# Attention blocks of a graph network: message sums one block later in the kernel's order, source gathers on both sides of the spreading of maxima

## The chip, the cores and the metric

One core of a Trainium2 chip runs the whole program. The metric is the device time of one execution in microseconds (us), as the median of three. The engines are TensorE (PE in the rows; PEld is its loading of weights), VectorE (DVE), ScalarE (ACT), GpSimd (POOL) and SyncE (SP), whose queue issues the loads of the stage.

## What is computed

Four graph layers follow each other on 6250 nodes with 64 features and 206250 edges: a message layer, a two-step graph convolution, an attention layer, and a second two-step convolution. Each adds its result to x and normalises. The change is in the attention layer alone:

```python
hn = (inputs_node @ W_node).reshape(n, H, D)
he = (inputs_edge @ W_edge).reshape(-1, H, DE)
w_q = jnp.einsum('nhd,hd->nh', hn, attn_query)
w_k = jnp.einsum('nhd,hd->nh', hn, attn_key)
w_e = jnp.einsum('ehd,hd->eh', he, attn_edge)
logits = jax.nn.leaky_relu(w_k[src] + w_q[dst] + w_e, negative_slope=0.01)
seg_max = jax.ops.segment_max(logits, dst, num_segments=n)
ex = jnp.exp(logits - seg_max[dst])
denom = jax.ops.segment_sum(ex, dst, num_segments=n)
attn = ex / denom[dst]
msg = hn[src] * attn[:, :, None]
out = jax.ops.segment_sum(msg, dst, num_segments=n)
```

## The kernel before, in words

**Tiling.** Nodes are cut into 49 blocks of 128 (NB). Edges were sorted earlier into cells, by the block of their destination and of their source. Block n of the attention stage takes the edges whose destinations lie in node block n: 50 tiles (TILES) of 128 edges. Gathers and sums by index are matmuls with matrices of zeros and ones in 8 bits, which an earlier stage wrote to memory and which are loaded again per block: `rt` (source, turned), `dh` (destination) and `dT` (destination, turned), 800 KB each, and `wv` with the edge weights and ids.

**The steps of a block n**, with the engine and the line where its instructions stand:

- `source_rows(n, groups)`, TensorE, L1680: gathers features and key products of the sources. Eight groups (HG: six of 7 tiles, two of 4, two matmuls a tile) go through a ring of three PSUM banks. ScalarE empties them with `keep_sources` (L1761) into HK.
- `weights(n)`, VectorE, L1838: adds the edge part. `turn_keys(n)`, TensorE, L1689: turns it.
- `turn_ids`, TensorE, L1696, `keep_ids`, ScalarE, L1779 and L1780, `fences`, POOL, L1812 to L1821: where segments begin in the sorted edges.
- `segment_max(n)`, VectorE, L1847 to L1853: a scan gives the maximum of each segment at its last edge (VL). `turn_back(n)`, TensorE, L1702: turns it back. `max_parts(n)`, VectorE, L1860 and L1861: splits it in two 16-bit parts.
- `spread_max(n)`, TensorE, L1710: 50 narrow matmuls with dh. `node_max(n)`, VectorE, L1867 to L1875: the maximum of each node, and with it QM.
- `node_to_edge(n)`, TensorE, L1720: the query product, 50 narrow matmuls with dT. `logits(n)`, VectorE, L1883 to L1887. `exponent(n)`, ScalarE, L1765.
- `messages(n, half)`, VectorE, L1893: features times exponentials, in two halves of 25 tiles. `high_part(n, half)`, ScalarE, L1772: their 16-bit high part, a cast. `low_part(n, half)`, VectorE, L1898: the rest, with two operands in SBUF.
- `sum_messages(n)`, TensorE, L1728: 50 matmuls with dh sum the messages by node into PSUM bank 6. `take_sums(n)`, VectorE, L1902: empties that bank.

**Order.** Each engine runs a list written out by hand, in order, and semaphores hold it where an input or a buffer is missing. The lists of the kernel before, for block n:

- TensorE: source_rows(n+1, 0 to 3), turn_back(n), sum_messages(n-2), spread_max(n), turn_ids(n+1), source_rows(n+1, 4 to 7), node_to_edge(n), turn_keys(n+1).
- ScalarE: exponent(n-1), keep_sources(n+1, 0 to 3), high_part(n-1, 0), keep_ids(n+1), high_part(n-1, 1), keep_sources(n+1, 4 to 7).
- VectorE: segment_max(n), messages(n-1, 0), max_parts(n), messages(n-1, 1), take_sums(n-3), low_part(n-1, 0), node_max(n), weights(n+1), low_part(n-1, 1), logits(n).
- POOL: fences(n+1).
- SyncE, one queue: rt(n), after the rows of block n-2; wv(n), after turn_keys(n-3); dh(n), after sum_messages(n-3); dT(n).

sum_messages(n) waits for both low parts of block n and for take_sums(n-1), since there is one bank for the sums. HK, dh and dT have three buffers, MB (the parts of the messages), rt and the keys two.

Of the kernel before, what the change touches and what calls it, by code (L numbers as in the profile page):

```python
# [21 lines left out]
NB = 49  # L22
# [1011 lines left out]
def gnn_kernel(nc, a, out):  # L1034
# [13 lines left out]
    with ctx:  # L1048
# [619 lines left out]
        def pe_attention(pe):  # L1668
# [29 lines left out]
            def turn_back(n):  # L1698
                pe.wait_ge(S("lasts"), n + 1)
                pe.wait_ge(S("ids_kept"), n + 1)  # L1700
                for k in range(HEADS):
                    last = pe.transpose(ps[:, 5, P + k * TILES:P + (k + 1) * TILES], VL[0:TILES, k, :], ident[0:TILES, 0:TILES])  # L1702
                last.then_inc(S("bk"), 1)
# [19 lines left out]
            def sum_messages(n):  # L1723
                pe.wait_ge(S("low_kept"), 2 * n + 2)
                if n >= 1:
                    pe.wait_ge(S("zd"), n)
                for t in range(TILES):
                    last = pe.matmul(ps[:, 6, 0:2 * KW_], dh[n % 3][:, t * P:(t + 1) * P], MB[n % 2][:, t, :, :].rearrange("p a f -> p (a f)"),  # L1728
                                     start=t == 0, stop=t == TILES - 1)
                last.then_inc(S("weighted"), 1)  # L1730
# [4 lines left out]
            source_rows(0, range(8))  # L1735
            turn_keys(0)
            for n in range(NB):
                if n + 1 < NB:
                    source_rows(n + 1, range(0, 4))
                turn_back(n)  # L1740
                if n >= 2:
                    sum_messages(n - 2)
                spread_max(n)
                if n + 1 < NB:
                    turn_ids(n + 1)
                    source_rows(n + 1, range(4, 8))
                node_to_edge(n)
                if n + 1 < NB:
                    turn_keys(n + 1)
            sum_messages(NB - 2)  # L1750
            sum_messages(NB - 1)

        def act_attention(act):
            def keep_sources(n, groups_):
                for j in groups_:
                    r = hk_at(n, j)
                    lo, hi = HG[j]
                    act.wait_ge(S("ring"), r + 1)
                    if n >= 3:
                        act.wait_ge(S("low_kept"), 2 * (n - 2))  # L1760
                    act.copy(HK[n % 3][:, lo:hi, :], ps[:, r % 3, 0:(hi - lo) * KW_].rearrange("p (t f) -> p t f", f=KW_)).then_inc(S("ring_kept"), 1)  # L1761

            def exponent(n):
                act.wait_ge(S("logit"), n + 1)
                act.activation(HK[n % 3][:, :, D:KW_], LQ[:, :, :], ACT.Exp).then_inc(S("exp"), 1)  # L1765

            def high_part(n, half):
                lo, hi = HALVES[half]
                act.wait_ge(S("msg"), 2 * n + half + 1)
                if n >= 2:  # L1770
                    act.wait_ge(S("weighted"), n - 1)
                act.copy(MB[n % 2][:, lo:hi, 0, :], HK[n % 3][:, lo:hi, :]).then_inc(S("high_kept"), 1)  # L1772

            def keep_ids(n):
                act.wait_ge(S("ids"), n + 1)
                if n >= 2:
                    act.wait_ge(S("lasts"), n - 1)
                    act.wait_ge(S("fences"), n - 1)
                act.copy(ext[n % 2][0:TILES, P + 1:P + 2], ps[0:TILES, 5, 0:1])  # L1779
                act.copy(ext[n % 2][0:TILES, 1:P + 1], ps[0:TILES, 5, 0:P]).then_inc(S("ids_kept"), 1)  # L1780

            keep_ids(0)
            keep_sources(0, range(8))
            for n in range(NB):
                if n > 0:
                    exponent(n - 1)
                if n + 1 < NB:
                    keep_sources(n + 1, range(0, 4))
                if n > 0:
                    high_part(n - 1, 0)  # L1790
                if n + 1 < NB:
                    keep_ids(n + 1)
                if n > 0:
                    high_part(n - 1, 1)
                if n + 1 < NB:
                    keep_sources(n + 1, range(4, 8))
            exponent(NB - 1)
            high_part(NB - 1, 0)
            high_part(NB - 1, 1)
# [29 lines left out]
        def dve_attention(dve):  # L1829
# [90 lines left out]
            for n in range(NB):  # L1920
                segment_max(n)
                if n > 0:
                    messages(n - 1, 0)
                max_parts(n)
                if n > 0:
                    messages(n - 1, 1)
                if n > 2:
                    take_sums(n - 3)
                if n > 0:
                    low_part(n - 1, 0)  # L1930
                node_max(n)
                if n + 1 < NB:
                    weights(n + 1)
                if n > 0:
                    low_part(n - 1, 1)
                logits(n)
            for half in range(2):
                messages(NB - 1, half)
            for half in range(2):
                low_part(NB - 1, half)  # L1940
            for n in range(NB - 3, NB):
                take_sums(n)
            dve.wait_ge(S("zd"), NB)
            den = ZD[:, :, D:KW_]
# [560 lines left out]
```

## Time and profile before

| | |
|---|---|
| median of 3 runs | 4378.67 us (4364.08 to 4378.83) |
| the profiled execution | 4378.83 us |
| its span, first to last instruction | 4377.0 us |
| TensorE matmuls busy | 2661.3 us (61%) |
| VectorE busy | 3094.8 us (71%) |
| ScalarE busy | 1779.5 us (41%) |
| granted TensorE clock, mean | 0.801 |

The attention blocks run from about 2798 to 3915 us of the span. Busy times are the sums of the instructions' own times on an engine; the granted clock is a share of 2.4 GHz. An idle stretch of an engine is listed with the instruction whose end released it.

### The profile page before, as it was taken

To read this page: it belongs to the slowest core of one execution; us is meant where nothing else is said; L and a number is where in the kernel's file an instruction comes from. 1 tells how busy PE (TensorE), PEld (TensorE's weight loads), DVE (VectorE), ACT (ScalarE), POOL (GpSimd) and SP (SyncE) were. 2 spreads that over 40 slices of the span, in tenths; PEclk is the share of its full clock that TensorE was granted. 3 is DMA by queue.
4 is the path that set the end of the run, shared out by engine and by line. 5 is a ranking of instruction groups with operands and counts; after the bars stand their busy time and mean duration, and the time that the engine had idled before them with its cause. 6 is when DMAs were issued, how large, how long until landed. Compare 5 with 4: busy or idle time off the path is not lost.

```text
span 4377.0 us, 80939 instructions
## 1 busy us (share of the span) xinstructions
PE 2661.3 (61%) x31311; PEld 2160.5 (49%) x31311; DVE 3094.8 (71%) x5877; ACT 1779.5 (41%) x3279; POOL 1973.2 (45%) x2034
## 2 busy tenths in 40 slices
PE   3555555555555555555556789666666666647693
PEld 2444444454454554444445445555565556534352
DVE  5888888888888887888876312677777777772405
ACT  1466556666566665666655000233333333320000
POOL 4777777777777777777771000111111111100000
PEclk9788888888788888888877899767667677668896
DMA  6565565654656656566445266233332333315551
GB/s 166 172 216 198 177 227 189 225 205 176 225 193 223 207 175 227 186 225 210 143 162 194 117 251 263 84 119 121 121 117 105 117 121 121 120 72 231 210 218 61
DMA packets 224920, 753.81 MB, mean 172 GB/s; under 512 B 68653, under 2 KB 82797, under 8 KB 218264
## 3 DMA queue, kind: packets, MB, share of 16 engines
q1 hardware_dynamic: 171736, 690.67, 43.0%
q0 software_dynamic: 52800, 57.90, 4.4%
q8 instruction: 257, 4.21, 0.4%
q14 instruction: 127, 1.04, 0.1%
HBM read 433.12 MB, written 315.25 MB: 171 GB/s over the span
## 4 chain that ended last, share of the span: by engine, by line
POOL 38%; PE 23%; DVE 19%; issue 14%; ACT 2%; DMA 1%; SPq 1%; POOLq 0%; ACTq 0%; DVEq 0%
POOL cells L2120 38%; PE ps L1394 12%; PE ps L1728 6%; DVE HK L1893 4%; DVE MB L1898 2%; ACT HK L1761 2%; PE ps L1710 1%; DVE SC L1847 1%; DVE SC L1851 1%; SPq L1981 1%; DVE QE L1883 1%; PE ps L1407 1%; PE ps L1286 1%; DMA RB<-cells 1%; DVE LQ L1885 1%
## 5 line engine op out<-in xcount | busy, mean ns | idle before, releaser
L2120 POOL DMA_INDIRECT cells<-rows,idx x1628 | 1764.8, 1084 | 551.7 <-issue 495.0
L2172 PE MATMUL ps<-hot,r_hot 128*128 128x256 fp8e4 x2450 | 445.7, 312 | 965.0 <-DVE hot L2399 938.8
L2275 ACT ACTIVATE TA<-ps 128x1024 fp8e4<-128x1024 f32 (+1 forms) x637 | 634.0, 995 | 847.6 <-PE ps L2172 825.2
L2172 PEld LDWEIGHTS ps<-hot,r_hot 128*128 128x128 fp8e4 x2450 | 212.5, 106 | 1110.4 <-DVE hot L2399 1076.5
L1812 POOL TENSOR_TENSOR step<-ext 50x129 f32<-50x129 f32 x49 | 20.6, 421 | 1338.3 <-ACT ext L1780 1338.3
L2398 DVE TENSOR_TENSOR r_hot<-iota_p,RB 128x512 fp8e4<-128x512 f32 (+1 forms) x637 | 423.0, 664 | 233.8 <-DMA RB<-cells 230.4
L1394 PE MATMUL ps<-AR,T 128*128 128x512 fp8e4 (+1 forms) x2744 | 532.5, 356 | 34.8 <-DVEq L1252 34.8
L2399 DVE TENSOR_TENSOR hot<-iota_p,RB 128x512 fp8e4<-128x512 f32 (+1 forms) x637 | 421.8, 662 | 0.0
L1394 PEld LDWEIGHTS ps<-AR,T 128*128 128x128 f16 x2744 | 270.8, 99 | 287.7 <-DVEq L1252 36.0
L1728 PE MATMUL ps<-MB,dh 128*128 128x136 f16 x2450 | 254.8, 296 | 188.1 <-DVE ZD L1902 188.1
L1680 PE MATMUL ps<-KN,rt 128*128 128x68 f16 x4900 | 247.5, 223 | 188.6 <-DMA rt<-r_turned 129.8
L2281 ACT CAST TD<-ps 128x512 fp8e4<-128x512 f32 (+1 forms) x637 | 361.5, 568 | 0.0
L1728 PEld LDWEIGHTS ps<-MB,dh 128*128 128x128 fp8e4 x2450 | 245.9, 136 | 193.8 <-issue 182.9
L1680 PEld LDWEIGHTS ps<-KN,rt 128*128 128x128 fp8e4 x4900 | 233.9, 118 | 210.7 <-DMA rt<-r_turned 144.9
L2411 DVE SCALAR_TENSOR_TENSOR Y<-mt,Y 128x256 f16<-128x256 f32 (+1 forms) x637 | 262.4, 412 | 83.2 <-ACT Y L2294 82.6
L2406 DVE SCALAR_TENSOR_TENSOR mt<-RB,scale_s,ps 128x256 f32<-128x256 f32 (+1 forms) x637 | 294.4, 462 | 0.0
L2154 PE MATMUL ps<-WE,xT 128*128 128x136 f32 (+1 forms) x1628 | 282.5, 312 | 12.2 <-ACT rows L2260 8.7
L2207 PE MATMUL ps<-Y,hot 128*128 128x129 f16 x2450 | 277.3, 240 | 0.7 <-DVE Y L2411 0.7
L2197 PE MATMUL ps<-G,TA 128*128 128x64 f16 x4900 | 276.4, 203 | 0.2 <-ACT TA L2275 0.2
L2197 PEld LDWEIGHTS ps<-G,TA 128*128 128x128 fp8e4 x4900 | 260.6, 106 | 30.8 <-ACT TA L2275 0.3
L2294 ACT ACTIVATE Y<-mt 128x256 f16<-128x256 f32 (+1 forms) x637 | 273.6, 430 | 0.4 <-DVE mt L2406 0.4
L2183 PE MATMUL ps<-hot 128*128 128x128 fp8e4 x2450 | 269.9, 238 | 0.0
(268 smaller groups left out, 4548.3 us busy)
## 6 DMA issues: line engine op xcount, KB each, us to landing
AR<-adj SPq DMA_DIRECT2D x196, 800.0 KB, 9.8
cells<-empty SPq DMA_DIRECT2D x49, 1750.0 KB
RB<-cells SPq DMA_DIRECT2D x49, 1750.0 KB, 7.7
xe<-edge_attr SPq DMA_DIRECT2D x73, 704.0 KB
d_hots<-hot SPq DMA_DIRECT2D x49, 800.0 KB
r_turned<-TA SPq DMA_DIRECT2D x49, 800.0 KB
adj<-TA SPq DMA_DIRECT2D x49, 800.0 KB
d_turned<-TD SPq DMA_DIRECT2D x49, 800.0 KB
```

Of the source, the lines that this page charges most:

```text
L1394: pe.matmul(ps[:, b0 + h, 0:(m1 - m0) * P].rearrange("p (m n) -> p m n", n=P), T2[:, t, :], AR[:, s0 + m0:s0 + m1, t * P:(t + 1) * P], sta ...
L1680: last = pe.matmul(ps[:, r % 3, (t - lo) * KW_:(t - lo + 1) * KW_], rt[n % 2][:, t * P:(t + 1) * P], KN[:, q, half, :], start=half == 0, s ...
L1728: last = pe.matmul(ps[:, 6, 0:2 * KW_], dh[n % 3][:, t * P:(t + 1) * P], MB[n % 2][:, t, :, :].rearrange("p a f -> p (a f)"), start=t == 0 ...
L2120: g.indirect_dma_start(out=cells, out_offset=bass.IndirectOffsetOnAxis(ap=idx[c % 4][0:m, u:u + 1], axis=0), in_=rows[c % 4][0:m, u, :], i ...
L2154: last = pe.matmul(ps[0:n, 1, v * 136:(v + 1) * 136], xT[:, k, 0:n], WE[:, :], start=True, stop=True)
L2172: last = pe.matmul(ps_ta[:, k, :, :], r_hot[g % 3][:, k, :], ident_and(i % 2, t), start=True, stop=t < NB)
L2197: last = pe.matmul(ps_gat[g % 2][:, k, :], TA[:, i % 2, 0, t * P:(t + 1) * P], G[:, q, half, :], start=half == 0, stop=half == 1)
L2275: act.activation(TA[:, i % 2, :, t0 * P:(t0 + n) * P].rearrange("p k (t n) -> p t k n", n=P), ps_ta[:, 0:n, :, :], ACT.Copy, scale=ONE8, s ...
L2281: act.copy(TD[:, i % 2, t0 * P:(t0 + n) * P], ps_dt[:, 0:n * P], saturate=False).then_inc(S("dt_kept"), 1)
L2398: TT(r_hot[g % 3][:, 0:n, :], at, RB[i % 2][:, t0:t0 + n, D + HEADS].unsqueeze(2).to_broadcast([P, n, P]), ALU.is_equal, saturate=False)
L2399: TT(d_hot[i % 2][:, t0:t0 + n, :], at, RB[i % 2][:, t0:t0 + n, D + HEADS + 1].unsqueeze(2).to_broadcast([P, n, P]), ALU.is_equal, saturat ...
L2406: STT(mt[g % 3][:, 0:n, :], RB[i % 2][:, t0:t0 + n, 0:D], scale_s[:, 0:1], ps_gat[g % 2][:, 0:n, :], ALU.mult, ALU.add).then_inc(S("mixed" ...
```

## The change

The lists of three engines are put in another order; no instruction is added or taken away, and no buffer changes. On TensorE turn_back(n) stands ahead of source_rows(n+1, 0 to 3), so that the two parts of the gather stand around turn_back's follower spread_max(n); the sum is that of block n-1 and stands at the end of block n, behind node_to_edge(n) and turn_keys(n+1). On ScalarE keep_sources(n+1, 4 to 7) stands ahead of high_part(n-1, 1). On VectorE take_sums takes block n-2 in place of n-3.

```diff
@@ pe_attention
             for n in range(NB):
+                turn_back(n)
                 if n + 1 < NB:
                     source_rows(n + 1, range(0, 4))
-                turn_back(n)
-                if n >= 2:
-                    sum_messages(n - 2)
                 spread_max(n)
                 if n + 1 < NB:
                     turn_ids(n + 1)
@@
                 node_to_edge(n)
                 if n + 1 < NB:
                     turn_keys(n + 1)
-            sum_messages(NB - 2)
+                if n >= 1:
+                    sum_messages(n - 1)
             sum_messages(NB - 1)
@@ act_attention
                 if n + 1 < NB:
                     keep_ids(n + 1)
+                    keep_sources(n + 1, range(4, 8))
                 if n > 0:
                     high_part(n - 1, 1)
-                if n + 1 < NB:
-                    keep_sources(n + 1, range(4, 8))
@@ dve_attention
                 if n > 0:
                     messages(n - 1, 1)
-                if n > 2:
-                    take_sums(n - 3)
+                if n > 1:
+                    take_sums(n - 2)
@@
-            for n in range(NB - 3, NB):
+            for n in range(NB - 2, NB):
                 take_sums(n)
```

## Rows read from the trace of the kernel before

**Rows 1.** Waits, 2900 to 3900 us: waiter, releaser, total us, times, longest us.

```profile
DVE c L1867 <- PE ps L1710: 212.7, 44, 5.4
PE ps L1728 <- DVE ZD L1902: 168.9, 44, 4.0
PE ps L1680 <- DMA rt<-r_turned: 120.9, 42, 3.9
```

**Rows 2.** Busy time by stretch: length, PE, PEld, DVE, ACT, POOL, PEclk, DMA share, GB/s.

```profile
3200.00:3500.00 300.00, 187.20 (x3384) 174.64 (x3385) 223.75 (x368) 97.90 (x170) 54.12 (x104) 0.70 0.30 115
```

**Rows 3.** Timeline of TensorE, one block: start, length, instruction, idle time before it and releaser.

```profile
3308.78 3.35 PE L1680 MATMUL ps<-KN,rt 128*128 128x68 f16 x56 [3.18 <-DMA rt<-r_turned]
3312.29 0.67 PE L1702 MATMUL ps<-ident,VL 50*128 50x50 f32 x4 [0.16 <-DVE VL L1853]
3316.76 4.50 PE L1728 MATMUL ps<-MB,dh 128*128 128x136 f16 x50 [3.80 <-DVE ZD L1902]
3321.09 1.41 PE L1710 MATMUL ps<-VB,dh 128*128 128x9 bf16 x50
```

**Rows 4.** Timeline of VectorE in the same block.

```profile
3306.61 1.03 DVE L1883 TENSOR_REDUCE QE<-ps 128x200 f32<-128x400 f32 x2
...
3311.56 0.68 DVE L1853 SCALAR_TENSOR_TENSOR VL<-step,SC 50x512 f32<-50x512 f32 x1
...
3316.32 0.29 DVE L1902 TENSOR_REDUCE ZD<-ps 128x68 f32<-128x136 f32 x1
3316.52 1.92 DVE L1898 TENSOR_TENSOR MB<-HK,MB 128x1700 f16<-128x1700 f32 x1
```

**Rows 5.** Timeline of TensorE: turn_back of blocks 1, 3 and 48.

```profile
2820.92 0.45 PE L1702 MATMUL ps<-ident,VL 50*128 50x50 f32 x4 [1.74 <-DVE VL L1853]
...
2856.07 0.45 PE L1702 MATMUL ps<-ident,VL 50*128 50x50 f32 x4 [0.29 <-DVE VL L1853]
...
3880.43 0.67 PE L1702 MATMUL ps<-ident,VL 50*128 50x50 f32 x4 [6.26 <-DVE VL L1853]
```

**Rows 6.** Timeline of TensorE: the longest sum of messages, and the last one.

```profile
3293.41 5.83 PE L1728 MATMUL ps<-MB,dh 128*128 128x136 f16 x50 [3.73 <-DVE ZD L1902]
...
3911.73 3.12 PE L1728 MATMUL ps<-MB,dh 128*128 128x136 f16 x50 [0.48 <-DVE ZD L1902]
```

**Rows 7.** Timeline: source_rows(1, 0 to 3), and ScalarE's copies of them.

```profile
2804.34 1.95 PE L1680 MATMUL ps<-KN,rt 128*128 128x68 f16 x56
...
2804.99 1.94 ACT L1761 COPY HK<-ps 128x476 f32<-128x476 f32 x4 [1.75 <-PE ps L1680]
```

**Rows 8.** Timeline of ScalarE in the block of rows 3: the fourth copy and the first cast.

```profile
3312.17 0.56 ACT L1761 COPY HK<-ps 128x476 f32<-128x476 f32 x1 [0.24 <-PE ps L1680]
3314.01 1.61 ACT L1772 CAST MB<-HK 128x1700 f16<-128x1700 f32 x1 [1.29 <-DVE HK L1893]
```

**Rows 9.** Busy time by stretch, as rows 2, inside that block.

```profile
3309.00:3312.30 3.30, 3.14 (x57) 2.97 (x54) 3.19 (x9) 2.17 (x5) 0.00 (x0) 0.50 0.00 0
...
3321.00:3323.80 2.80, 2.80 (x92) 2.67 (x89) 1.19 (x4) 1.10 (x3) 0.70 (x2) 1.00 0.57 151
```

**Rows 10.** Timeline of block 2: VectorE's two low parts, POOL's keepn, the next logits.

```profile
2824.94 1.92 DVE L1898 TENSOR_TENSOR MB<-HK,MB 128x1700 f16<-128x1700 f32 x1
...
2829.55 1.48 POOL L1821 TENSOR_SCALAR keepn<-step 50x512 f32<-50x512 f32 x1
2829.60 2.34 DVE L1898 TENSOR_TENSOR MB<-HK,MB 128x1700 f16<-128x1700 f32 x1
...
2831.87 1.04 DVE L1883 TENSOR_REDUCE QE<-ps 128x200 f32<-128x400 f32 x2
```

**Rows 11.** The loads of rt (L1658).

```profile
DMA to landing us min/median/max: 4.2/8.5/9.3
```

**Rows 12.** Timeline of block 48 and the last sum but one.

```profile
3891.58 0.21 DVE L1867 TENSOR_SCALAR c<-ps 128x50 f32<-128x50 f32 x1 [5.00 <-PE ps L1710]
...
3906.27 4.98 PE L1728 MATMUL ps<-MB,dh 128*128 128x136 f16 x50 [10.70 <-DVE ZD L1902]
```

## The prediction, made before the changed kernel ran

> **What bounds the kernel now.** I read the list of waits of 2900 to 3900 us first. It has three that repeat in each of 44 blocks: VectorE waits 4.8 us (212.7/44) for TensorE's spread_max before node_max, TensorE 3.8 us (168.9/44) for take_sums before sum_messages, and 2.9 us (120.9/42) for the load of rt before source_rows [rows 1]. No engine is full: the stage table gives VectorE 224 busy us in 300, TensorE 187, ScalarE 98, at a granted clock of 0.70 [rows 2]. So order sets the time. The timelines of one block show the ring: sum_messages(n-2) starts 0.15 us after take_sums ends, at 3316.76, and runs 4.50 us; spread_max stands behind it in TensorE's queue and ends near 3322.5; VectorE finished low_part(n-1, 0) at 3318.44 and can't go on before that [rows 3, 4]. The inputs of that sum are a block old. It is late only because it waits for a bank that take_sums frees, and that call stands late in VectorE's queue. A block takes (3880.43 - 2856.07)/45 = 22.76 us from turn_back to turn_back [rows 5].
>
> **The change.** Take as zero the start of logits, 3306.61 in that block.
>
> sum_messages(n-1) now goes behind node_to_edge and turn_keys. It needs low_part(n-1, 1), which ends at about 0, and take_sums(n-2), done long before, so it starts at 0.2. Behind it in TensorE's queue wait turn_back(n+1), source_rows(n+2, 0 to 3) and spread_max(n+1). A sum takes 3.12 us at the end of the stage, 4.50 in the block shown and 5.83 at most [rows 3, 5, 6]; it ends at 3.3 to 6.0. turn_back could not begin before segment_max ends, at 3311.56 + 0.68 - 3306.61 = 5.63 [rows 4]. So the sum costs 0 to 0.3 us on that path; its cover is logits and segment_max, and VectorE does messages(n, 0) before it asks for turn_back's result. Without the cover the sum would cost its 3.1 to 5.8 us.
>
> source_rows 0 to 3 now begin after turn_back (0.45 to 0.67 us [rows 3, 5]), at 6.1 to 6.7; they used to run from 3308.78, while VectorE did segment_max [rows 3]. This is the new price. ScalarE empties them, and high_part(n, 0) stands behind those copies in its queue. From the first matmul to the end of the fourth copy it is 2804.99 + 1.94 - 2804.34 = 2.59 us where TensorE had the full clock [rows 7], and 3312.17 + 0.56 - 3308.78 = 3.95 us in the block shown, where the granted clock was 0.50, the 1.2 GHz level [rows 3, 8, 9]. Copies end at 8.7 or 10.65, the cast (1.61 us [rows 8]) at 10.3 or 12.3. VectorE, which has the messages, the maxima's parts and take_sums before it, is ready for low_part(n, 0) at 3316.52 - 3306.61 = 9.91 [rows 4]. So the wait moves there: 0.4 us at full clock, 2.4 us at half. spread_max (1.41 us [rows 3]) ends at 9.6 to 12.1, while low_part runs 1.9 us more, so the wait of 4.8 us is gone.
>
> From low_part(n, 0) to the next logits I take block 2 of the kernel before. It has no sum in it and VectorE runs without a stall: 2831.87 - 2824.94 = 6.93 us, with POOL's fences beside it as they will be now [rows 10]. A block so takes 10.3 + 6.93 = 17.25 us at full clock, 12.3 + 6.93 = 19.2 us at half, and 9.91 + 6.93 = 16.84 us if no cast is waited for.
>
> high_part(n-1, 1) now comes after keep_ids and source copies 4 to 7, which take no longer than copies 0 to 3 (1.94 us [rows 7]; about 0.3 for keep_ids is an estimate). They follow the first cast, so the second is ready near 14.2 or 16.2, and VectorE wants it 4.7 us after the first (2829.60 - 2824.94 [rows 10]), at 15.0 or 17.0. It costs nothing with 0.8 us to spare; if that is gone it costs the lack, up to the cast's 1.6 us.
>
> take_sums(n-2) in place of (n-3) finds its sum 4 us done: nothing. SP's queue: the load of dh(n) waits for sum(n-3), and dT(n), rt(n+1) and wv(n+1) are queued behind it. The sum came so late that rt, which lands 8.5 us after its issue, kept TensorE waiting [rows 1, 11]. Now sum(n-3) ends at the head of block n-1, and rt(n+1) is wanted a block later: over 10 us to spare, nothing. The loads take a DMA share of 0.30 of 22.76 us = 6.8 us [rows 2], which fits in any of the blocks above. The memory areas that a load overwrites are freed by the same waits.
>
> **The clock** decides between 17.25 and 19.2. In the block shown it was 0.50 from 3309.0 on, after TensorE had stood idle 3.18 us, and 1.00 from 3321.0, when it had worked from 3316.76 on [rows 3, 9]. A sum of 4.50 to 5.83 us in place of 3.12 says that the clock is also down at its head, after 3.80 idle us [rows 3, 6]. Before source_rows 0 to 3 TensorE will have worked since node_to_edge (about -3) but for the 0 to 2.3 us between sum and turn_back; one idle stretch of about 3 us stays, ahead of node_to_edge. I expect both levels in turn, as now, and take the middle, 18.2 us.
>
> **Sum.** 45 blocks x (22.76 - 18.2) = 205 us. Ahead of them blocks 1 and 2 took 2856.07 - 2820.92 = 35.2 us [rows 5]; two of 18.2 are 36.4, a loss of 1.2. In block 0 spread_max now stands behind 56 matmuls of 1.95 us [rows 7], part of them beside max_parts: between 0 and 1.95, I take 1.1. A loss of 2.3. Behind them block 48 loses its 5.00 us wait [rows 12], and one of the two last sums (5.46 us from start to start [rows 6, 12]) is done earlier; the last one then runs after 10 idle us and not at full clock, 2 us longer: 8.4 gained. Together 211. The profiled execution took 4378.83 us (span 4377.0), within 0.2 us of the median 4378.67: 4378.8 - 211 = 4168 us. Nothing before or after attention is touched.
>
> **A rule of the skill.** In block 2 low_part takes 2.34 us beside POOL's keepn of 1.48 us, against a usual 1.92 [rows 4, 10]. The Trainium skill (SBUF — State Buffer, "SBUF: two separate sides") says that a VectorE instruction with two SBUF inputs and a GpSimd instruction exclude each other, the later one blocked for the whole of the other. By it such a meeting costs up to 1.48 us and not the 0.42 that the row shows; the sum goes by the row.
>
> **Rivals.**
> - *Full clock.* If the bursts are dense enough, TensorE keeps 2.4 GHz: 17.25 us, 45 x 5.51 + 6 = 254 less, 4125 us. For it: fewer gaps in a shorter block. Against: the clock falls today after gaps of about 3 us, and one such gap stays.
> - *Half clock in the chain.* source_rows always meet 1.2 GHz: 19.2 us, 45 x 3.56 + 6 = 166 less, 4213 us. For it: today those very matmuls run there [rows 9]. Against: they now follow a sum, not an idle stretch.
> - *The port.* fences now start behind the first cast, inside low_part, so keepn meets L1898 in every block. If a meeting costs 1.48 in place of 0.42, 46 blocks pay 1.06 each: 4168 + 49 = 4217 us. Against it: the 2.34 us of rows 10, beside such a keepn. The page named above is the rule behind this case.
> - *No gain.* The ring of waits closes elsewhere at 22.8 us, such as rt landing a block late. It would need a landing of some 20 us against 8.5: 4378 us.
> - *Slower: the sum outgrows its cover.* Past the cover every microsecond goes through turn_back, source_rows, the cast and low_part: the block is the sum + 0.2 + 0.67 + 3.95 + 1.61 + 6.93 = sum + 13.4. Slower than 22.76 from a sum of 9.4 us, 187 ns a matmul. A sum of 10.5 would give 23.9 us and 4378 + 45 us = 4423. For it: it now runs beside VectorE's scan and ScalarE's work; against: 117 ns is the most seen (5.83/50 [rows 6]).
>
> **How the numbers follow.** Forecast (17.7 to 18.7 us a block, 4146 to 4191) 0.50; full clock or better 0.21; half clock 0.16; the port 0.05; no gain 0.04; slower 0.03; 0.01 for a time between 4217 and 4357. This measurement tells about 0.5%, 22 us. Faster 0.93, same 0.04, slower 0.03. The range takes in the first rival's 4125 and reaches near the second's 4213: 4125 to 4213.
>
> **What would show it.** Right: no wait of VectorE at L1867 nor of TensorE for take_sums or rt; a new wait at L1898 for the cast L1772, 0.4 to 2.4 us; sum_messages starting about 0.2 us after L1898; turn_back every 18 us. Wrong: turn_back waiting more than 0.4 us for a sum, weights or the second low_part waiting for ScalarE, L1898 longer than 2.4 us, or blocks of 20 us and more.

## The result, and the profile after

The changed kernel takes **4120.09 us** (median of 4 runs, 4112.81 to 4123.84) against 4373.35 us (median of 4, 4364.08 to 4378.83) for the kernel before in the same comparison: a ratio of **0.9421, 95% interval 0.9397 to 0.9445**. The sign, and the waits that were to go, came out as predicted. The time did not: it lies 48 us under the forecast of 4168 and 5 us under the range's low end of 4125. Times of kernels given below without a range are of a single execution.

The profiled execution took 4112.81 us (span 4110.9), 266.0 less than that of the kernel before. Read as starts of turn_back (L1702 in both kernels) the stage gives:

```profile
2814.06 0.67 PE L1702 MATMUL ps<-ident,VL 50*128 50x50 f32 x4 [5.29 <-DVE VL L1851]
...
2849.88 0.45 PE L1702 MATMUL ps<-ident,VL 50*128 50x50 f32 x4 [1.38 <-DVE VL L1851]
...
3622.74 0.45 PE L1702 MATMUL ps<-ident,VL 50*128 50x50 f32 x4 [0.45 <-DVE VL L1851]
```

These are the calls of blocks 1, 3 and 48 on TensorE's timeline, as in [rows 5]. From the second to the third it is 772.86 us, or 17.17 a block, in place of 22.76: **251.5 us less over 45 blocks**. The stretch from turn_back of block 48 to the last take_sums takes 26.7 us in place of 34.8, 8.1 less. Blocks 0 to 2 cost 2.7 us more. The remaining 8.9 us lie before attention, in code that the change doesn't touch (turn_back of block 0 starts that much earlier), and 0.3 behind it: 251.5 + 8.1 - 2.7 + 8.9 + 0.3 = 266.1, the difference of the two spans. The 8.9 is scatter of one execution, of the size by which executions of one kernel differ (4364 to 4379 before). Most blocks take 17.13 us; the mean is raised by three of them, blocks 6, 24 and 25, with 18.32, 17.35 and 17.87 us.

The waits from 2900 to 3600 us (engine, what waited, on what: sum, count, longest), to be set against [rows 1]. TensorE's lines changed little between the two kernels; VectorE's low_part is now L1896, the cast L1771:

```profile
DVE MB L1896 <- ACT MB L1771: 10.1, 45, 0.8
...
PE ps L1720 <- DVE QM L1873: 117.5, 40, 3.3
```

All three waits of [rows 1] are gone. VectorE waits for the casts and, once, for a source copy: 40 of the 45 waits are ahead of the first low_part, 0.19 us in the usual block, and 5 ahead of the second, up to 0.77 us, in blocks that come back below. TensorE's long wait is now for VectorE's maxima, 117.5/40 = 2.9 us ahead of node_to_edge.

The windows of 3200 to 3500 us and of two parts of one block (window, length, PE, PEld, DVE, ACT and POOL busy, then granted clock, DMA share and GB/s):

```profile
3200.00:3500.00 300.00, 214.34 (x4489) 193.79 (x4490) 287.38 (x493) 121.09 (x224) 100.26 (x144) 0.85 0.40 151
...
3307.60:3310.80 3.20, 2.83 (x25) 2.27 (x23) 3.13 (x5) 0.00 (x0) 0.35 (x1) 0.51 0.02 5
...
3310.80:3314.80 4.00, 2.44 (x39) 2.25 (x37) 3.86 (x10) 0.37 (x1) 0.00 (x0) 1.00 0.21 40
```

VectorE is busy 287.4 of 300 us, against 224 in [rows 2]: it now bounds the stage. The clock rose from 0.70 to 0.85. In this block it stands at 0.51, the 1.2 GHz level, in the window around the head of the sum, and at 1.00, 2.4 GHz, from 3310.8 to 3314.8. TensorE's timeline of that block shows why this matters:

```profile
3306.24 1.43 PE L1720 MATMUL ps<-QM,dT 128*128 128x16 f16 x50 [3.29 <-DVE QM L1873]
...
3308.91 4.00 PE L1728 MATMUL ps<-MB,dh 128*128 128x136 f16 x50 [0.37 <-DVE MB L1896]
...
3314.47 0.45 PE L1702 MATMUL ps<-ident,VL 50*128 50x50 f32 x4 [1.56 <-DVE VL L1851]
3314.85 1.96 PE L1680 MATMUL ps<-KN,rt 128*128 128x68 f16 x56
```

The sum (L1728) starts at low clock behind the idle 3.29 us and takes 4.00 us where at full clock it takes 3.12 [rows 6]. It ends 1.56 us before turn_back can start, and source_rows 0 to 3 (L1680) then take 1.96 us: full clock. VectorE in the same block:

```profile
3308.78 1.04 DVE L1881 TENSOR_REDUCE QE<-ps 128x200 f32<-128x400 f32 x2
...
3318.97 1.93 DVE L1896 TENSOR_TENSOR MB<-HK,MB 128x1700 f16<-128x1700 f32 x1 [0.19 <-ACT MB L1771]
3320.82 0.20 DVE L1865 TENSOR_SCALAR c<-ps 128x50 f32<-128x50 f32 x1
...
3323.65 2.33 DVE L1896 TENSOR_TENSOR MB<-HK,MB 128x1700 f16<-128x1700 f32 x1
3325.90 1.04 DVE L1881 TENSOR_REDUCE QE<-ps 128x200 f32<-128x400 f32 x2
```

node_max (L1865) follows the first low_part at once, where it waited 4.8 us before [rows 1]. From logits to logits it is 3325.90 - 3308.78 = 17.12 us, of which 0.19 is a wait: 16.93 us of VectorE's own work.

### The profile page after: what moved, and what is told of

Its sections match the earlier page's. It is cut to its first block, busy times and chain, and to the rows that moved or that the text cites. A ratio compares the mean times of both kernels' runs of the same rounds, so it can differ in the third digit from the quotient of the medians.

```text
span 4110.9 us, 80939 instructions
## 1 busy us (share of the span) xinstructions
PE 2567.6 (62%) x31311; PEld 2059.3 (50%) x31311; DVE 3075.0 (75%) x5877; ACT 1760.7 (43%) x3279; POOL 2044.9 (50%) x2034
## 3 DMA queue, kind: packets, MB, share of 16 engines
q8 instruction: 257, 4.21, 0.4%
q14 instruction: 127, 1.04, 0.1%
## 4 chain that ended last, share of the span: by engine, by line
POOL 42%; DVE 19%; PE 18%; issue 15%; ACT 3%; SPq 1%; DMA 1%; POOLq 0%; DVEq 0%; ACTq 0%
POOL cells L2118 42%; PE ps L1394 13%; DVE MB L1896 4%; ACT MB L1771 2%; DVE SC L1845 1%; SPq L1979 1%; DVE SC L1849 1%; PE ps L1680 1%; DVE QE L1881 1%; PE ps L1407 1%; ACT HK L1760 1%; PE ps L1286 1%; DVE VL L1851 1%; DVE LQ L1883 1%; DVE m L1869 1%
## 5 line engine op out<-in xcount | busy, mean ns | idle before, releaser
L1810 POOL TENSOR_TENSOR step<-ext 50x129 f32<-50x129 f32 x49 | 92.1, 1881 | 1007.5 <-ACT ext L1779 1007.5
L1394 PE MATMUL ps<-AR,T 128*128 128x512 fp8e4 (+1 forms) x2744 | 532.3, 356 | 34.8 <-DVEq L1252 34.8
L1423 ACT COPY OT<-ps 128x896 f32<-128x896 f32 x28 | 25.4, 906 | 599.4 <-PE ps L1397 599.4
L1760 ACT COPY HK<-ps 128x476 f32<-128x476 f32 (+1 forms) x392 | 175.5, 528 | 212.2 <-PE ps L1680 211.5
L1728 PE MATMUL ps<-MB,dh 128*128 128x136 f16 x2450 | 232.7, 281 | 22.4 <-DVE MB L1896 17.7
L1728 PEld LDWEIGHTS ps<-MB,dh 128*128 128x128 fp8e4 x2450 | 223.9, 129 | 44.3 <-DVE MB L1896 44.3
```

The costliest lines, as they stand in the source:

```text
L1394: pe.matmul(ps[:, b0 + h, 0:(m1 - m0) * P].rearrange("p (m n) -> p m n", n=P), T2[:, t, :], AR[:, s0 + m0:s0 + m1, t * P:(t + 1) * P], sta ...
```

## Which part of the change pays

In the new order the sum of a block is issued earlier than before: sum_messages(n-1) at the end of block n, where it stood in the middle of block n+1. "One block later" in the title is the block whose sum the list names. Two theories. **A**: the place of the sum did it; the order of turn_back and source_rows, and ScalarE's order, add nothing to that or cost a little. **B**: the sum's move needs the others beside it. The first kernel is the one before with the sum and take_sums moved and nothing else:

```diff
                 turn_back(n)
-                if n >= 2:
-                    sum_messages(n - 2)
                 spread_max(n)
...
                     turn_keys(n + 1)
-            sum_messages(NB - 2)
+                if n >= 1:
+                    sum_messages(n - 1)
             sum_messages(NB - 1)
...
-                if n > 2:
-                    take_sums(n - 3)
+                if n > 1:
+                    take_sums(n - 2)
...
```

> The kernel before with the message sum alone moved: sum_messages(n-1) behind node_to_edge and turn_keys, take_sums(n-2). source_rows(n+1, 0 to 3) stay ahead of turn_back(n), and ScalarE's order stays. Theory A, the late sum was the whole cost and the other two edits bring nothing: VectorE becomes the engine that is always busy, a block takes 16.9 to 17.2 us and the kernel about 4120 us, 0.942 of before. Since source_rows then starts right behind the sum (about 4.3 to 6 us after the start of logits), the copies end before the messages are ready and no cast is waited for, so it may even be 0.2 us a block shorter than the changed kernel. Theory B, the gathers must stand around spread_max for the gain: turn_back waits for the sum and for 56 matmuls (2 to 3.4 us), VectorE waits 1 us or more for its result, a block takes over 18 us and the kernel over 4160 us.

Measured: 4101.36 us (4094.65 to 4114.35), ratio 0.9398 [0.9369, 0.9428], (3608.83 - 2842.73)/45 = 17.02 us a block. TensorE, then VectorE:

```profile
3313.14 5.18 PE L1728 MATMUL ps<-MB,dh 128*128 128x136 f16 x50 [0.31 <-DVE MB L1897]
...
3318.15 1.95 PE L1680 MATMUL ps<-KN,rt 128*128 128x68 f16 x56
3320.03 0.45 PE L1702 MATMUL ps<-ident,VL 50*128 50x50 f32 x4
```

```profile
3323.15 1.92 DVE L1897 TENSOR_TENSOR MB<-HK,MB 128x1700 f16<-128x1700 f32 x1
```

source_rows run straight behind the sum, at full clock, before turn_back, and low_part waits for nothing. The sum's place alone gives the whole gain.

The second kernel leaves the sum where it was and does the two other edits:

```diff
             for n in range(NB):
+                turn_back(n)
                 if n + 1 < NB:
                     source_rows(n + 1, range(0, 4))
-                turn_back(n)
                 if n >= 2:
...
                     keep_ids(n + 1)
+                    keep_sources(n + 1, range(4, 8))
                 if n > 0:
                     high_part(n - 1, 1)
-                if n + 1 < NB:
-                    keep_sources(n + 1, range(4, 8))
```

> The kernel before with the other two edits alone: turn_back(n) ahead of source_rows(n+1, 0 to 3), and ScalarE's copies 4 to 7 ahead of the second cast; sum_messages(n-2) stays between turn_back, source_rows and spread_max. Theory A: spread_max still stands behind the sum, so VectorE still waits for it at node_max; but the sum no longer comes before source_rows have run, and rt is wanted 3 us later, so some of the wait for rt goes. I expect 20.5 to 22 us a block, against 22.76 and 17.13, and 4270 to 4345 us. Theory B (the gathers carry the gain): under 18.5 us a block and under 4190 us.

Measured: 4266.8 us (4262.62 to 4285.56), ratio 0.9784 [0.975, 0.9817], 20.47 us a block, a little under what was expected. TensorE and VectorE:

```profile
3300.83 3.30 PE L1728 MATMUL ps<-MB,dh 128*128 128x136 f16 x50 [0.51 <-DVE ZD L1901]
...
3316.84 0.66 PE L1702 MATMUL ps<-ident,VL 50*128 50x50 f32 x4 [6.59 <-DVE VL L1852]
3317.44 3.35 PE L1680 MATMUL ps<-KN,rt 128*128 128x68 f16 x56
```

```profile
3302.45 1.93 DVE L1897 TENSOR_TENSOR MB<-HK,MB 128x1700 f16<-128x1700 f32 x1 [1.77 <-ACT MB L1772]
...
3305.41 0.21 DVE L1866 TENSOR_SCALAR c<-ps 128x50 f32<-128x50 f32 x1 [1.04 <-PE ps L1710]
```

This is the picture that the prediction feared for the changed kernel: source_rows behind an idle stretch at 3.35 us, and a cast wait of 1.77 us. Even so the kernel gains 2%. The sum starts 4.5 us behind turn_back, as in the kernel before [rows 3], but it now follows source_rows with 0.51 us of idle time ahead of it, not 3.80, and takes 3.30 us, not 4.50 to 5.83. No wait for rt is left either. VectorE waits 1.77 us for the cast and 1.04 us for spread_max, in place of 4.8 us for spread_max alone. So much of this gain is the clock at the sum. The gains don't add: 2.2% for these edits alone, 6.0% for the sum alone, 5.8% together. Beside the moved sum they change little, and not for the better as far as medians tell (the intervals of 0.9398 and 0.9421 overlap).

ScalarE's order alone, put back to what it was in the changed kernel:

```diff
                     keep_ids(n + 1)
-                    keep_sources(n + 1, range(4, 8))
                 if n > 0:
                     high_part(n - 1, 1)
+                if n + 1 < NB:
+                    keep_sources(n + 1, range(4, 8))
```

> The changed kernel with ScalarE's list as before: the second cast ahead of source copies 4 to 7. The first cast ends at about 10.1 us after the start of logits, the second would end near 12.1 and the copies near 13.8, and VectorE asks for weights near 14.5. If that is right the edit was worth nothing: 17.1 us a block, within 10 us of the changed kernel. If the copies come too late, VectorE waits at weights, up to 1 us a block and 45 us.

Measured: 4113.35 us, 17.15 us a block. In the usual block of 17.13 us it is worth nothing either way.

## What holds the clock up

The prediction put the block at 18.2 us for a clock that would be high in some blocks and low in others. It was high for source_rows 0 to 3 in every block from block 2 on: 1.96 us in 46 of 46. Block 1, where no sum stands ahead of turn_back and TensorE had been idle for 5.29 us, has the rival's picture within the changed kernel itself, and took 18.70 us:

```profile
2814.66 3.35 PE L1680 MATMUL ps<-KN,rt 128*128 128x68 f16 x56
```

**Theory A** for it: the sum itself, slow at its head, keeps TensorE at work to within 2 us of turn_back. Then less work in the sum must give a slower kernel. The rival: more work on TensorE costs and less gains, as on any shared path. In the first of two kernels each sum has 2 of its 50 matmuls, so that it leaves out 48 of 50 tiles of the sums; in the second each is done twice:

```diff
-                for t in range(TILES):
+                for t in (0, TILES - 1):
```

> The changed kernel with sum_messages cut to 2 of its 50 matmuls (the output is then without most of the messages). TensorE has 3 to 5.8 us less to do in each block. Theory A, the sum is hidden and what matters is the clock at which source_rows 0 to 3 run: TensorE now stands idle for about 5 us between turn_keys and turn_back, the clock is at 1.2 GHz for source_rows (3.35 us in place of 1.96), the first cast comes 1.4 us later, VectorE waits some 1.5 us for it, and the kernel is SLOWER by 40 to 80 us (18.3 to 19.0 us a block), though it does less. Theory C, VectorE sets the time and TensorE's clock does not matter: 17.1 us a block, no change. Theory D, TensorE's work is on the path: faster.

```diff
-                for t in range(TILES):
+                for t in 2 * list(range(TILES)):
```

> The changed kernel with every message sum done twice over (100 matmuls, the second pass starts the bank anew, so the result is the same). It prices what lies past the sum's cover of 5.6 us. Two passes take 6.2 us at full clock and 7.5 to 9 us with the clock down at their head, so turn_back starts at 6.5 to 9 us after the start of logits in place of 5.7, and all of it goes through source_rows, the cast and the low part: a block of (end of sums) + 0.45 + 2.59 + 1.61 + 6.93, which is 18.1 to 20.3 us, and 45 to 145 us more in all. If the sum were on no path at all (a cover far longer than I worked out), nothing would change.

Measured: **4180.1 us with 96% of the sum's work taken away**, 60 us more than the changed kernel, at 18.68 us a block. TensorE and VectorE of that kernel:

```profile
3302.05 0.66 PE L1702 MATMUL ps<-ident,VL 50*128 50x50 f32 x4 [5.15 <-DVE VL L1851]
3302.64 3.35 PE L1680 MATMUL ps<-KN,rt 128*128 128x68 f16 x56
...
3315.19 0.41 PE L1728 MATMUL ps<-MB,dh 128*128 128x136 f16 x2 [0.33 <-DVE MB L1896]
```

```profile
3308.13 1.93 DVE L1896 TENSOR_TENSOR MB<-HK,MB 128x1700 f16<-128x1700 f32 x1 [1.77 <-ACT MB L1771]
```

Idle 5.15 us, then source_rows in 3.35 us for 1.96, and a cast wait of 1.77 us for 0.19: 1.58 more, which accounts for the 18.68 - 17.17 = 1.51 us a block. This is the prediction's half-clock rival in pure form, 18.7 us where I had worked out 19.2; the difference is that the 19.2 let a slow sum push turn_back to 6.0 us as well, and no sum stands in its way here. The sums done twice:

```profile
3307.72 7.05 PE L1728 MATMUL ps<-MB,dh 128*128 128x136 f16 x100 [0.39 <-DVE MB L1896]
...
3314.70 0.45 PE L1702 MATMUL ps<-ident,VL 50*128 50x50 f32 x4
3315.08 1.96 PE L1680 MATMUL ps<-KN,rt 128*128 128x68 f16 x56
```

4207.44 us, 19.12 a block. The doubled sums take 6.8 to 8.4 us, past the cover of 5.6; turn_back stands behind them with no wait of its own, and the block grows with the sum; source_rows run at full clock. So the sum's cover ends where the prediction had it. The slower rival's price was too high: this block is 18.54 us long, the sum and 11.5 us, where the rival's sum + 13.4 gives 20.4, since it took source_rows and their copies at half clock. The real sum, 3.8 to 5.4 us in all blocks but one, lies between both harms.

Next the idle time ahead of the sum was filled in the changed kernel: `fill(bank, b, count)` issues that many matmuls of 68 columns, into columns that nothing reads. Were the low clock at the sum's head a cost, this would gain:

```diff
                     source_rows(n + 1, range(4, 8))
+                if n >= 1:
+                    pe.wait_ge(S("logit"), n)
+                fill(3, n % 3, 60)
                 node_to_edge(n)
```

> The changed kernel with 60 spare matmuls of 68 columns ahead of node_to_edge, in TensorE's last idle stretch of 3.29 us (their result is overwritten). They take 2.2 us at full clock. If the clock no longer limits the changed kernel: sums go from 3.8 to 5.2 us down to about 3.1 us, yet a block stays at 17.13 us, only the three longer blocks (18.32, 17.35, 17.88 us) fall to 17.13, and the kernel gains about 2 us, nothing that can be measured. If the clock at the head of the sum is still on the path: a block gets shorter by up to 1 us, 45 us in all.

Measured: 4133.37 us, 17.38 a block; the expectation missed. TensorE in block 3, and in a later block:

```profile
2855.29 3.13 PE L1728 MATMUL ps<-MB,dh 128*128 128x136 f16 x50 [0.81 <-DVE MB L1903]
...
2860.85 0.67 PE L1702 MATMUL ps<-ident,VL 50*128 50x50 f32 x4 [2.42 <-DVE VL L1858]
2861.45 3.35 PE L1680 MATMUL ps<-KN,rt 128*128 128x68 f16 x56
...
3209.98 0.45 PE L1702 MATMUL ps<-ident,VL 50*128 50x50 f32 x4 [2.42 <-DVE VL L1858]
3210.36 1.96 PE L1680 MATMUL ps<-KN,rt 128*128 128x68 f16 x56
```

The sum runs in 3.13 us, so it is done 2.42 us before turn_back, and in block 3 source_rows meet the low clock. It is so in 11 of the 46 blocks from block 2 on, which take 17.4 to 18.7 us; in 23 others the same idle stretch of 2.3 to 2.4 us stands ahead of turn_back and source_rows take 1.96 us. So a faster sum can move the low clock to where it costs; what decides in which blocks is not shown. To hold the clock up there as well, a second filler went behind the sum:

```diff
                     sum_messages(n - 1)
+                if n + 2 < NB:
+                    r = hk_at(n + 2, 0)
+                    pe.wait_ge(S("ring_kept"), r - 2)
+                    fill(r % 3, n % 3, 45)
```

> e5 with 45 more spare matmuls between sum_messages and turn_back. In e5 the sum ran at full clock, ended after 3.13 us and left TensorE idle for 2.4 us ahead of turn_back; source_rows 0 to 3 then took 3.35 us in part of the blocks, and those took 18.3 to 18.7 us. Theory F, that idle stretch alone lowers the clock where it is on the path, and a slow head of the sum is what keeps the changed kernel fast: with the stretch filled, source_rows take 1.96 us in all blocks and every block 17.1 us, 20 us less than e5 (4133 us). Theory G, spare matmuls cost by themselves (their loads of weights, the power they draw): this one is as slow as e5 or slower.

Measured: 4145.83 us, 17.48 a block. The half on the clock held: source_rows 0 to 3 took 1.96 us in all blocks from block 2 on. The half on the time missed. In some blocks the sum was slow all the same, and the filler behind it pushed turn_back out; in others there was a stop:

```profile
3002.87 5.85 PE L1728 MATMUL ps<-MB,dh 128*128 128x136 f16 x50 [0.81 <-DVE MB L1907]
...
3050.80 1.77 PE L1680 MATMUL ps<-KN,rt 128*128 128x68 f16 x28 [1.81 <-issue]
```

What a steady full clock alone would bring stays open. It can't be much: VectorE's own 16.93 us are the floor, 0.24 us a block under the mean measured, 11 us over 45 blocks.

How much of the kernel before was clock? The same fillers in its two idle stretches, ahead of the sum and behind turn_keys:

```diff
                 if n >= 2:
+                    pe.wait_ge(S("logit"), n)
+                    fill(3, (n - 2) % 3, 60)
                     sum_messages(n - 2)
...
                     turn_keys(n + 1)
+                if n + 2 < NB:
+                    r = hk_at(n + 2, 0)
+                    pe.wait_ge(S("ring_kept"), r - 2)
+                    fill(r % 3, n % 3, 50)
```

> The kernel before with spare matmuls in its two long idle stretches, 60 ahead of sum_messages and 50 behind turn_keys, so that TensorE's clock stays at 2.4 GHz. It prices the clock in the old order. If the clock is a part of the 22.76 us: the sum falls from 4.5 to 5.8 us to about 3.1 us on the path, a block to 20.5 to 21.3 us, and the kernel by 65 to 100 us, which leaves the other 3.5 to 4 us of the 5.6 us a block to the order alone. If the order is all of it and the clock nothing: 22.0 us or more a block. If the clock is all of it: 17.1 us.

Measured: 4272.66 us, 94 less than 4366.99 for the kernel before on that chip, from 110 more matmuls a block. Its waits, 2900 to 3500 us:

```profile
DVE c L1877 <- PE ps L1710: 83.4, 29, 4.3
...
PE ps L1728 <- DVE ZD L1912: 52.5, 29, 2.0
...
PE ps L1680 <- DMA rt<-r_turned: 17.9, 22, 2.2
```

All three waits of [rows 1] stay, shorter: 2.9 us for VectorE, 1.8 and 0.8 for TensorE. The block is 20.81 us. Of the 5.59 us a block that the change gained, 22.76 - 20.81 = 1.95 come with the fillers alone in the old order, and 20.81 - 17.17 = 3.64 only with the new one. An order that takes idle stretches away is paid twice, as far as this one pair shows.

## The stops of TensorE

The changed kernel has stops of TensorE inside source_rows, which the profile puts down to "issue": it shows nothing that TensorE waits for. They come in series of four or five blocks running, from 2857, from 3184 and from 3526 us, with none between. The first and the fourth of the first series on TensorE's timeline, and the row of the waits of 2850 to 3580 us:

```profile
2856.89 0.52 PE L1680 MATMUL ps<-KN,rt 128*128 128x68 f16 x6 [1.60 <-issue]
...
2908.45 1.63 PE L1680 MATMUL ps<-KN,rt 128*128 128x68 f16 x26 [2.58 <-issue]
```

```profile
PE ps L1680 <- issue: 18.4, 13, 2.6
```

The matmuls between the stop and the end of their group number 6, 13, 19 and 26 in four blocks running: the stop moves by a fixed number of instructions a block. That speaks for a theory (H) on how the engine is fed with instructions: the refill of TensorE's instructions is late when the loads of sources and hots run at that moment. Rival: the stops don't depend on the loads. The test puts the loads later:

```diff
                     sp.wait_ge(S("weighted"), n - 2)
+                    sp.wait_ge(S("qm"), n)
                 sp.dma_start(dh[n % 3][:, :].bitcast(F32), d_hots[n]).then_inc(S(f"dh{n % 3}"), 16)
```

> The changed kernel with one more wait in SyncE's queue: the load of dh(n), and so dT(n) and rt(n+1) behind it, waits until node_max(n-1) is done. In the changed kernel TensorE stops 13 times between 2850 and 3580 us for 1.6 to 2.6 us in the middle of source_rows, with nothing that the profile names as the releaser; the kernel before has no such stop, nor has the kernel with the sum alone moved. The loads are issued about 4 us after the start of logits and run until about 13, across source_rows; with the wait they are issued near 14.5. Theory H, the stops come from instructions that arrive late beside the loads: they vanish, and the odd blocks of 17.3 to 18.3 us with them (6 us or less in all), while rt lands near the start of source_rows and may cost up to 0.5 us a block. Theory I, the stops belong to the place in the program and not to the loads: as many as before.

Measured: 4151.03 us, 17.80 a block, and no stop at all where there were 13. But rt came late, more than expected. Waits of 2850 to 3580 us, and TensorE in the block that met one of the longest:

```profile
PE ps L1681 <- DMA rt<-r_turned: 23.7, 27, 1.3
```

```profile
3303.72 3.06 PE L1681 MATMUL ps<-KN,rt 128*128 128x68 f16 x56 [1.25 <-DMA rt<-r_turned]
```

The 27 waits for rt, 0.88 us each, are most of what the blocks grew by. In four blocks source_rows also met the low clock behind them (2.77 to 3.35 us); in the 23 others with a wait of 0.5 to 1.24 us they took 1.96. The stops went with the loads' new place, as H has it; but the kernel before, the one with the sum moved alone and the one with the sums cut, none of which has that wait, show no stop either.

What ends a stop can be read from the trace. The page lists a DMA queue of the kind "instruction" (`q8 instruction: 257, 4.21, 0.4%`: packets, MB, share). In the attention stage it carries two packets a block, each in flight for about 1 us, and each of the changed kernel's 13 stops ends 1.2 to 1.5 us after one of them has landed. Over all the kernels here it is 105 stops of 105, at 1.2 to 1.6 us. So in a stop TensorE waits, by this reading, for its next instructions. Why these come late in some blocks, and what the loads have to do with it, stays open.

The stops cost little: 18.4 us of them lie mostly in time that TensorE would wait, and the three long blocks raise the mean from 17.13 to 17.17, 2 us in all. In those, source copies 4 to 7 come late, and in the new order the second cast stands behind them; VectorE in block 6:

```profile
2912.05 1.93 DVE L1896 TENSOR_TENSOR MB<-HK,MB 128x1700 f16<-128x1700 f32 x1 [0.67 <-ACT MB L1771]
```

With ScalarE's order put back, a block with a stop of 2.41 us took 17.46 us; block 6, with one of 2.58, took 18.32.

## VectorE as the bound

With VectorE full, its own work is what is left to cut. In the changed kernel POOL's fences meet the low parts. POOL and ScalarE of the same block as above:

```profile
3319.22 1.94 POOL L1810 TENSOR_TENSOR step<-ext 50x129 f32<-50x129 f32 x1 [11.27 <-ACT ext L1779]
...
3323.59 1.48 POOL L1819 TENSOR_SCALAR keepn<-step 50x512 f32<-50x512 f32 x1
```

POOL's small subtraction starts in the first low_part and lasts 1.94 us, where it took 0.40 in the kernel before; it ends 0.26 us after that low_part (starts and ends on POOL are rough in this profile). keepn meets the *second* one, which takes 2.33 us for 1.92. The Trainium skill (SBUF — State Buffer, "SBUF: two separate sides") has a VectorE instruction with two SBUF inputs and a GpSimd instruction that reads SBUF shut each other out, the later one for the whole of the other. The 0.40 that became 1.94 fits that. The second low_part does not: it started 0.06 us behind a keepn of 1.48 and gained 0.41, and the measurement decides. keepn went to ScalarE:

```diff
+            def keep_fences(n):
+                act.wait_ge(S("fences"), n + 1)
+                if n >= 2:
+                    act.wait_ge(S("lasts"), n - 1)
+                act.activation(keepn[n % 2][0:TILES, :, :], step2[n % 2][0:TILES, 0:P].unsqueeze(1).to_broadcast([TILES, HEADS, P]),
+                               ACT.Copy, scale=-BIG).then_inc(S("keeps"), 1)
...
-                g.tensor_scalar(keepn[b][rows_t, :, :], step2[b][rows_t, 0:P].unsqueeze(1).to_broadcast([TILES, HEADS, P]), -BIG, None, ALU.mult).then_inc(S("fences"), 1)
...
```

> The changed kernel with keepn (128x512 products of the fences on 50 partitions, 1.48 us on POOL) computed by ScalarE at the end of its list for the block. Theory A, VectorE is the bound and POOL's keepn lengthens its second low part from 1.92 to 2.33 us: the low part goes back to 1.92, a block to about 16.7 us, and the kernel gains 15 to 22 us over the changed kernel (4120 us). Theory E, the wait for the first cast takes its place (VectorE comes to it 0.4 us earlier relative to nothing that moves on TensorE): the start of all steps moves with VectorE, so this should not be so, but then the gain is under 5 us. If POOL's other instructions then collide with it in keepn's place, the low part stays above 2.2 us.

Measured: 4096.24 us (4087.57 to 4102.96), ratio 0.9372 [0.9351, 0.9393], 16.83 us a block, 16.70 in most. VectorE and ScalarE:

```profile
3316.33 1.91 DVE L1905 TENSOR_TENSOR MB<-HK,MB 128x1700 f16<-128x1700 f32 x1
```

```profile
3316.25 0.63 ACT L1785 ACTIVATE keepn<-step 50x512 f32<-50x512 f32 x1 [1.46 <-POOL wrap L1828]
```

The second low_part is back at 1.91 us, and the block lost 0.43 in the usual case (17.13 to 16.70). On the same footing it went to the first kernel of all, the one with the sum's move alone:

> The message sum alone moved (4101 us, 17.07 us a block) and keepn computed by ScalarE at the end of its list. In e8 that took the second low part from 2.33 to 1.92 us and the block from 17.13 to 16.70 us. If the 17.07 us are VectorE's own, this gives 16.5 to 16.7 us a block and about 4080 us, less than both kernels and the least so far. If TensorE sets them (its sum of 5.2 us, 56 source matmuls and turn_back end 0.13 us after VectorE asks), the block stays at 16.9 us or more and the kernel at 4095 us or more.

Measured: **4078.22 us (4075.36 to 4087.29), ratio 0.9337 [0.9309, 0.9365]**, (3585.76 - 2846.01)/45 = 16.44 us a block. It beats both kernels, the changed one by 42 us: the sum behind the query product, source_rows left ahead of turn_back, ScalarE's order left as it was, keepn on ScalarE.

A last try took the 0.19 us of cast wait, with node_max ahead of low_part, in the kernel with keepn on ScalarE:

```diff
                     take_sums(n - 2)
+                node_max(n)
                 if n > 0:
                     low_part(n - 1, 0)
-                node_max(n)
```

> e8 (4096 us, 16.70 us a block) with node_max ahead of low_part(n-1, 0) in VectorE's list. spread_max ends about 9.6 us after the start of logits and VectorE is free at 9.7, so it has nothing to wait for, and the wait of 0.19 us for the first cast goes: 16.5 us a block and 5 to 10 us less. Against it: POOL's small steps now lie beside node_max and slow its short instructions, as in the kernel before (0.41 in place of 0.21 us): up to 0.5 us a block and 25 us more.

Measured: 4094.0 us, ratio 0.9374 [0.9346, 0.9402], 16.85 a block: nothing gained. The cast wait went, but short operations of VectorE grew, now that they fall elsewhere in POOL's work. The groups of VectorE's instructions of 2900 to 3500 us (count, busy time, mean ns, idle before) have the same two operations of node_max, first in this kernel, then in the one that it was made from:

```profile
L1879 DVE SCALAR_TENSOR_TENSOR m<-m,T 128x4 f32<-128x4 f32 x35 | 13.4, 384 | 1.2
L1880 DVE SCALAR_TENSOR_TENSOR m<-m 128x4 f32<-128x4 f32 x35 | 10.7, 306 | 1.2
```

```profile
L1879 DVE SCALAR_TENSOR_TENSOR m<-m,T 128x4 f32<-128x4 f32 x36 | 7.5, 208 | 1.2
L1880 DVE SCALAR_TENSOR_TENSOR m<-m 128x4 f32<-128x4 f32 x36 | 5.9, 163 | 1.2
```

Together 690 ns for 371: 0.32 us, more than the 0.19 that was to be won. POOL is at work beside them in both kernels. They are long, 0.41 and 0.32 us, in the 31 of 35 blocks where each starts within 0.1 us of the start of one of POOL's two small TENSOR_TENSORs of 0.39 us and ends with it; they are short where they meet the end of one, or another operation of POOL.

## Why the prediction was right, and where it was wrong

**The failed step is the clock** that source_rows 0 to 3 meet: "I expect both levels in turn, as now, and take the middle, 18.2 us." The block took 17.17, and 45 x 1.03 = 46 us of the 48 us between forecast and time are this term. The step looked at the idle stretch that stays ahead of node_to_edge and let it speak for source_rows. But between the two stands the sum. It takes the low clock on itself (4.00 for 3.12 us), under a cover of 5.6 us where this costs nothing, and it fills that cover, so that source_rows follow hard on it. The prediction's own sentence, that TensorE "will have worked since node_to_edge (about -3) but for the 0 to 2.3 us between sum and turn_back", had the answer in it: an ending of 3.3 us after the start of logits, which gives the 2.3, belongs to a sum at full clock, and a slow sum leaves less. The two ends exclude each other, and I averaged over them. With the sum cut, source_rows took 3.35 us in most blocks and the block 18.7; with a full-clock sum that leaves 2.4 us, they met the low clock in 11 of 46 blocks, and the mean was 17.38, still far from 18.2.

**The range** ended at the full-clock rival's 4125, exactly on a case to which it gave 0.21 and without room for that case's own scatter. The cast wait in it was 0.4 us and measured 0.19, VectorE's own block 16.84 and measured 16.93: 17.25 against 17.13 in most blocks. That is 45 x 0.08 = 4 us by the mean; the low end was missed by 5.

The other terms:
- The sum starts 3308.91 - 3308.78 = 0.13 us after logits (0.2 predicted), as soon as the second low_part ends, and its cover holds: turn_back waits for segment_max, not for the sum, in all blocks but one, where the sum took 5.85 us. Right.
- The waits for spread_max, take_sums and rt go. Right.
- The wait moves to the first low_part: right in place, 0.19 us in size, below the 0.4 of the low end.
- From low_part to logits: 6.93 us predicted from block 2, 3325.90 - 3318.97 = 6.93 measured.
- ScalarE's second cast costs nothing: right in the usual block, by the kernel with the old order. One of the prediction's own signs of being wrong, the second low_part waiting for ScalarE, did show in 7 blocks, 0.12 to 0.77 us each, all in or next to the series of stops of TensorE.
- Start of the stage: 2.3 us predicted, 2.7 measured, but not where it was looked for: block 0 cost 2.1 (1.1 predicted), blocks 1 and 2 together 0.7 (1.2). Its end: 8.4 against 8.1.
- The port rival's price of 1.48 a meeting did not come; 0.41 was paid, as in [rows 10], and already counted in the 6.93. Its premise held: fences start inside the first low_part, and keepn, late behind a POOL step of 1.94 us, meets the second in most blocks.
- Not foreseen: the stops of TensorE, small in cost. The slower rival's sum + 13.4 was too dear by 1.9 us, by the kernel with the sums done twice; that changes no other term.

## What to carry to other kernels

Where TensorE's clock falls and rises within a block, ask which matmuls stand first behind the idle stretch, and whether anything waits for them: work with cover to spare belongs there, work on the critical chain behind it. Such covering work should end close to when the chain starts; making it shorter can cost, as the 48 matmuls taken away did with 60 us. How short is too short this case leaves open: the same 2.4 us of idle time went both ways. When a forecast turns on two states, follow each one through to its own end before taking a middle, and let the range reach past the outer case, not to it.

## What the runs showed of the hardware

- The sum of 50 matmuls took 3.12 to 5.85 us by the clock that it met. After idle stretches of 5.15 us (sums cut) source_rows took 3.0 to 3.35 us in every block; after stretches of 2.3 to 2.4 us (filled kernel) they took 2.28 to 3.35 us in 11 blocks and 1.96 in 23; after stretches of up to 1.74 us (changed kernel) 1.96 in all 46.
- TensorE stopped for up to 2.6 us, in series of four or five blocks 327 and 342 us apart, at a place that moved by 6 or 7 matmuls a block; every stop ended 1.2 to 1.6 us after a packet of the "instruction" queue had landed.
- A POOL operation of 0.40 us lasted 1.94 beside a VectorE operation with two SBUF inputs; VectorE's operations of four elements a partition took 0.41 and 0.32 us where they started with one of POOL's small TENSOR_TENSORs, and 0.21 and 0.16 beside the end of one or another operation of POOL.
